# First graph attention of a two-layer GNN: node sums kept in PSUM and moved by ScalarE, one-hots moved to VectorE

## The diff under test

The slots' products are accumulated in PSUM over all slots of a block; ScalarE writes the start value into PSUM and copies the sum out at the end. The blocks are walked twice: 25 runs end at slot 178 at the latest (start value zero), 25 more runs start from what the first walk left in SBUF. Two PSUM buffers hold runs and take turns, so TensorE addresses them by a register; the third is left to the lookups. A run without slots is still copied out and its successor prepared. The one-hots are made by VectorE with one is_equal each, in 10 buffers. 4 lookups run before slot 0 in place of 9, and two of the sum's clearing stores on VectorE and GpSimd are gone.

```diff
@@ vector: slots2 (tables), after the old ones
+                    e.tensor_scalar(run_no[:, :], slot_no[:, :], float(S0), float(NB), ALU.is_ge, ALU.mult).then_inc(*V.inc())
...
+                    e.tensor_scalar(acc_at[:, :], acc_lim[:, :], 1, 10, ALU.bitwise_and, ALU.arith_shift_left).then_inc(*V.inc("run table"))
@@ vector: first_half
-                for _ in largest(0, lambda: ()):
+                for _ in largest(0, one_more):
                     pass
-                e.wait_ge(*V.last())
-                e.memset(acc1[:, 0:3136], 0.0).then_inc(*V.inc("acc clear"))
+                for i in early:
+                    found_b(i)
@@ vector: slots
-            def add_heads(s):
...
-                d = acc1[:, bass.ds(b * W1, W1)].rearrange("p (u w) -> p u w", u=2)
-                e.tensor_tensor(d, d, pbig[RING["slot", s][0]].rearrange("p (u w) -> p u w", u=2)[:, :, 0:260], ALU.add).then_inc(head_add, 1)
             for s in range(NS):
-                r = s % NR
+                r, so = s % NR, s % RO
+                if s >= RO:
+                    e.wait_ge(head_mm, s - RO + 1)
+                for k in range(2):
+                    e.tensor_scalar(ohs[so][:, k, :], iota[:, :], ndl[:, k, s:s + 1], None, ALU.is_equal).then_inc(head_oh, 1)
...
                 e.tensor_tensor(bv, bv, col(exps_ps[:, s % 8, :], 65), ALU.mult).then_inc(head_mul, 1)
-                if s >= 2:
-                    add_heads(s - 2)
-                    for i in AFTER.get(s - 2, ()):
-                        found_b(i)
+                for i in AFTER.get(s - LOOK_LAG, ()) if s >= LOOK_LAG else ():
+                    found_b(i)
@@ lookups: which slot each follows, which PSUM buffer
-            AFTER.setdefault(-1 if i_ < LOOKS_A + 9 else int((i_ - LOOKS_A - 9) * 1.85), []).append(i_)
+            AFTER.setdefault(-1 if i_ < LOOKS_A + 4 else int((i_ - LOOKS_A - 4) * 1.75), []).append(i_)
+        LOOK_LAG = 3
+            u_ = i_ % 3 if i_ < LOOKS_A + len(AFTER[-1]) else 2
@@ scalar
+            def prepare(r):
+                phase, b = divmod(r, NB)
+                i = acc1[:, W1 * b:W1 * (b + 1)].rearrange("p (u w) -> p u w", u=2) if phase else bc(mzero[:, :].rearrange("p (a b) -> p a b", a=1), [P, 2, W1 // 2])
+                e.activation(run_sum(r), i, ACT.Copy).then_inc(acc_ready, 1)
+
             exps(0)
-            for s in range(NS):
...
-                    e.activation(oht[:, k, :], iota[:, :], ACT.Abs, bias=ndl[:, k, s:s + 1]).then_inc(*own.inc())
-                    e.wait_ge(*own.last())
-                    e.activation(oh[:, so, k, :], oht[:, k, :], ACT.Relu, bias=1.0, scale=-1.0).then_inc(head_oh, 1)
-                if s == MARK["less max", 1] + 4:
+            prepare(0)
+            prepare(1)
...
+            for r in range(RUNS):
+                if r % 4 == 0:
+                    e.load(run_regs, run_end[0:1, r:r + 4])
+                e.reg_alu(run_at, run_regs[r % 4], 1, ALU.max)
+                e.wait_ge(head_mm, run_at)
+                b = r % NB
+                e.activation(acc1[:, W1 * b:W1 * (b + 1)].rearrange("p (u w) -> p u w", u=2), run_sum(r), ACT.Copy).then_inc(acc_out, 1)
+                if r + 2 < RUNS:
+                    e.wait_ge(acc_out, r + 1)
+                    prepare(r + 2)
+                if r == NB - 1:
                     exps(1)
@@ tensor: slots
+                if s % 4 == 0:
...
+                    e.load(col_regs, acc_at[k0:k0 + 1, w0:w0 + 4])
+                    e.load(lim_regs, acc_lim[k0:k0 + 1, w0:w0 + 4])
+                e.reg_alu(lim, lim_regs[s % 4], 1, ALU.max)
+                e.wait_ge(acc_ready, lim)
                 e.wait_ge(head_oh, 2 * s + 2)
                 e.wait_ge(head_mul, s + 1)
-                e.wait_ge(*(V("found", 8, before[1]) if before[0] == "look" else (head_add, before[1] + 1)))
+                c = e.snap(col_regs[s % 4], donate=True, min_val=0, max_val=1024)
                 for u in range(2):
                     for k in range(2):
-                        t = e.matmul(pbig[b][:, 512 * u:512 * u + 260], oh[:, so, k, :], hrows[2 * r + k][:, 260 * u:260 * (u + 1)],
-                                     start=(k == 0), stop=(k == 1))
+                        t = e.matmul(ps[:, 512 * u:512 * u + 2048][:, bass.ds(c, 260)], ohs[so][:, k, :], hrows[2 * r + k][:, 260 * u:260 * (u + 1)],
+                                     start=False, stop=True, skip_group_check=True)
                 t.then_inc(head_mm, 1)
@@ gpsimd: gathers
-            e.memset(acc1[:, 3136:6400], 0.0).then_inc(pool_clear, 1)
-            e.wait_ge(*V("leaky", 0))
-            e.memset(acc1[:, 6400:], 0.0).then_inc(pool_clear, 1)
@@ sync: second half's exponentials are written at slot
-            written = min(MARK["less max", 1] + 12, 192)
+            written = S0 + 8
```

More of the change, by code:

```diff
@@ L37 @@
 W1 = 520
+RO = 10
+S0 = 178
+RUNS = 2 * NB
 OT = {8: 3, 1: 4}
@@ L207, in program @@
         srci = mid[:, 2 * J + 1024:].bitcast(I32).rearrange("p (u n) -> p u n", u=2)
-        br = sb("br", [4, P], I32)
+        acc_at = sb("acc_at", [4, P], I32)
+        acc_lim = sb("acc_lim", [4, P], I32)
+        run_endf = sb("run_endf", [1, 64])
+        run_end = sb("run_end", [1, 64], I32)
+        slot_no = sb("slot_no", [4, P])
         cr = sb("cr", [4, P], I32)
@@ L233, in program @@
         oh = sb("oh", [P, 4, 2, P])
-        oht = sb("oht", [P, 2, P])
         exb = sb("exb", [P, 8, 16])
@@ L265, in program, with run_sum @@
         pbig = [ps[:, 1024 * i:1024 * (i + 1)] for i in range(3)]
+        def run_sum(r):
+            return pbig[(r + 1) % 2].rearrange("p (u w) -> p u w", u=2)[:, :, 0:W1 // 2]
         tp = [bank(4), bank(5)]
@@ L342, in program @@
         hrows = [t[:, W1 * k:W1 * (k + 1)] for t in hpair for k in range(2)]
+        run_no = small[0:4, 128:256]
+        ohs = [oh[:, i, :, :] for i in range(4)] + [a4[:, 544 + 256 * i:800 + 256 * i].rearrange("p (k n) -> p k n", k=2) for i in range(RO - 4)]
         foundb = [t.rearrange("p b w -> p (b w)")[:, 0:128] for t in (stat[:, :, :], den[:, :, :])]
@@ L411, in program @@
         pe_look, pe_carry = sem("pe_look"), sem("pe_carry")
-        head_oh, head_mm, head_add, head_mul, head_ex = (sem(n) for n in ("head_oh", "head_mm", "head_add", "head_mul", "head_ex"))
+        head_oh, head_mm, head_mul, head_ex = (sem(n) for n in ("head_oh", "head_mm", "head_mul", "head_ex"))
+        acc_ready, acc_out = sem("acc_ready"), sem("acc_out")
         act_elu, act_heads2 = sem("act_elu"), sem("act_heads2")
-        pool_clear, pool_own = sem("pool_clear"), sem("pool_own")
+        pool_own = sem("pool_own")
         act_own = sem("act_own")
         V = Steps(sem("vector_step"))
-        NCONST = 17
+        NCONST = 18
         NACC = [3 if i == 0 else 2 for i in range(DG)]
@@ L430, in program @@
                         SCALED[number_, name_, o_] = NB // GRP + len(SCALED) + 1
[L432 to L437, removed]
         def vector(e):
-            regs = [e.alloc_register(f"vb{i}") for i in range(4)]
             def plan(sh, n, top, o, ci, name):
@@ L686, in job @@
                     plan(8, 4, NC, 336, 67, "plan2")
+                    e.tensor_scalar(run_endf[:, 0:NB - 1], small[0:1, 65:64 + NB], float(S0), None, ALU.min).then_inc(*V.inc())
+                    e.tensor_copy(run_endf[:, NB:2 * NB - 1], small[0:1, 65:64 + NB]).then_inc(*V.inc())
+                    e.memset(run_endf[:, NB - 1:NB], float(S0)).then_inc(*V.inc())
+                    e.memset(run_endf[:, 2 * NB - 1:64], float(NS)).then_inc(*V.inc())
+                    e.wait_ge(*V.last())
+                    e.tensor_copy(run_end[:, :], run_endf[:, :]).then_inc(*V.inc("run ends"))
                 elif kind == "turned":
@@ L719, in job @@
                     e.wait_ge(pe_prep, PREP[name])
-                    e.tensor_scalar(ndl[:, name[1], :], mp[1][:, :], -1.0, None, ALU.mult).then_inc(*V.inc(name))
+                    e.tensor_copy(ndl[:, name[1], :], mp[1][:, :]).then_inc(*V.inc(name))
                 elif kind == "slots2":
                     e.wait_ge(pe_prep, PREP["slots2"])
-                    e.tensor_copy(br[:, :], mp[1][0:4, 0:P]).then_inc(*V.inc())
+                    e.tensor_scalar(run_no[:, :], slot_no[:, :], float(S0), float(NB), ALU.is_ge, ALU.mult).then_inc(*V.inc())
+                    e.wait_ge(*V.last())
+                    e.scalar_tensor_tensor(out=run_no[:, :], in0=run_no[:, :], scalar=1.0, in1=mp[1][0:4, 0:P], op0=ALU.add, op1=ALU.add).then_inc(*V.inc())
                     e.tensor_copy(cr[:, :], mp[1][0:4, P:2 * P]).then_inc(*V.inc("slots2"))
+                    e.wait_ge(*V.last())
+                    e.tensor_copy(acc_lim[:, :], run_no[:, :]).then_inc(*V.inc())
+                    e.wait_ge(*V.last())
+                    e.tensor_scalar(acc_at[:, :], acc_lim[:, :], 1, 10, ALU.bitwise_and, ALU.arith_shift_left).then_inc(*V.inc("run table"))
             def conv(number, name, o):
@@ L853, in found @@
```

(87 more changed lines are left out.)

## What the kernel has to compute

```python
h = relu(layernorm(x))
feat = (h @ W).reshape(n_nodes, H, D)
e = leaky_relu(el[src] + er[dst], 0.2)
m = segment_max(e, dst)
ex = exp(e - m[dst])
denom = segment_sum(ex, dst)
alpha = ex / denom[dst]
out = segment_sum(alpha[:, :, None] * feat[src], dst)   # n_nodes x 512
```

## The kernel as it stood

| | |
|---|---|
| median of 3 runs | 3177.37 us (3172.44 to 3180.47) |
| profiled execution: time, span | 3176.71 us, 3174.8 us |
| PE, DVE, ACT, POOL busy | 2643.3, 2335.1, 1279.6, 1000.9 us |
| L1715 PE products of the slots (2008 + 1312) | 531.7 + 331.8 us busy |
| L1170 DVE rows times exponentials | 1231 ns each |
| L1158 DVE block sum, x415 | 287.3 us busy, 272.4 us idle before, mostly for PE |
| L1365 + L1367 ACT one-hots, x830 each | 333.3 + 256.9 us busy |
| L1824 POOL gathers, x502 and x328 | 480.7 + 313.6 us busy |

### Its profile

One profiled execution on the slowest core, in us unless ns is written; L12 is line 12 of the kernel. 1 busy time (PEld: TensorE's weight loads), 2 busy tenths in 40 slices (PEclk: granted clock), 3 DMA queues, 4 the chain that ended last, 5 costly groups with the idle time before them and its releaser, 6 DMA issues.

```text
span 3174.8 us, 51543 instructions
## 1 busy us (share of the span) xinstructions
PE 2643.3 (83%) x18059; PEld 1984.4 (63%) x18059; DVE 2335.1 (74%) x3121; ACT 1279.6 (40%) x3089; POOL 1000.9 (32%) x1235
## 2 busy tenths in 40 slices
PE   4777776999989999895989888777777677877999
PEld 2666665545445555794777777555555555776888
DVE  7999997897334444887888788866666666877786
ACT  7888885010001112002444444454545445503343
POOL 3000000012102223005666666566666666001000
PEclk8999999999989999997999999889988988978999
DMA  4444446434467773314666666566666666052453
GB/s 138 186 169 184 171 171 228 151 116 133 148 216 257 259 259 130 106 58 134 200 195 198 191 195 188 174 186 187 189 187 189 185 190 191 23 195 83 147 169 105
DMA packets 311101, 538.20 MB, mean 170 GB/s; under 512 B 108482, under 2 KB 213460, under 8 KB 310596
## 3 DMA queue, kind: packets, MB, share of 16 engines
q1 hardware_dynamic: 241700, 309.63, 29.0%
q0 software_dynamic: 69152, 225.28, 23.5%
HBM read 420.89 MB, written 115.11 MB: 169 GB/s over the span
## 4 chain that ended last, share of the span: by engine, by line
PE 55%; DVE 27%; ACT 5%; another core or an unknown queue 5%; issue 5%; DMA 2%; POOL 1%; DVEq 0%; SPq 0%; ACTq 0%; POOLq 0%
PE ps L1715 20%; PE ps L1496 14%; PE ps L1703 8%; DVE a L586 8%; PE ps L1632 5%; DVE a L581 3%; DVE a L582 3%; PE ps L1400 2%; DVE a L1158 2%; ACT oht L1365 2%; DVE a L830 1%; ACT oh L1367 1%; PE ps L1630 1%; PE ps L1522 1%
## 5 line engine op out<-in xcount | busy, mean ns | idle before, releaser
L1715 PE MATMUL ps<-a,oh 128*128 128x260 f32 x2008 | 531.7, 422 | 133.5 <-ACT oh L1367 62.5
L1824 POOL DMA_INDIRECT a<-t,mid x502 | 480.7, 958 | 438.7 <-DVE cin L940 167.9
L1365 ACT ACTIVATE oht<-iota,mid 128x128 f32<-128x128 f32 x830 | 333.3, 402 | 619.8 <-PE ps L1715 390.8
L1496 PE MATMUL ps<-a 128*128 128x512 f32 x1200 | 554.9, 602 | 13.3 <-DVE a L763 13.3
L1715 PEld LDWEIGHTS ps<-a,oh 128*128 128x128 f32 x2008 | 408.1, 210 | 237.5 <-ACT oh L1367 108.3
L1158 DVE TENSOR_TENSOR a<-a,ps 128x520 f32 x415 | 287.3, 692 | 272.4 <-PE ps L1715 173.1
L1463 PE MATMUL ps<-a 128*128 128x200 bf16 x1568 | 320.2, 255 | 108.4 <-issue 50.3
L1715 PE MATMUL ps<-wts,oh 128*128 128x260 f32 x1312 | 331.8, 407 | 87.9 <-DVE wts L1170 42.0
L1824 POOL DMA_INDIRECT wts<-t,mid x328 | 313.6, 956 | 173.9 <-issue 81.8
L1496 PEld LDWEIGHTS ps<-a 128*128 128x128 f32 x1200 | 218.7, 192 | 221.4 <-issue 215.4
L1715 PEld LDWEIGHTS ps<-wts,oh 128*128 128x128 f32 x1312 | 255.3, 202 | 152.6 <-ACT oh L1367 84.8
(11 more groups left out here) (327 smaller groups left out, 3919.7 us busy)
## 6 DMA issues: line engine op xcount, KB each, us to landing
a<-at_d SPq DMA_DIRECT2D x60, 1280.0 KB, 6.1
at_d<-a SPq DMA_DIRECT2D x49, 800.0 KB, 3.3
mt_d<-a SPq DMA_DIRECT2D x49, 800.0 KB, 4.9
a<-mt_d SPq DMA_DIRECT2D x30, 1280.0 KB
a<-trlo_d SPq DMA_DIRECT2D x49, 512.0 KB
ot_d<-a SPq DMA_DIRECT2D x49, 320.0 KB, 5.7
a<-ot_d SPq DMA_DIRECT2D x49, 256.0 KB, 3.2
a<-t,mid POOLq DMA_INDIRECT x502
```

Of the source, the lines that this page charges most:

```text
L1365: e.activation(oht[:, k, :], iota[:, :], ACT.Abs, bias=ndl[:, k, s:s + 1]).then_inc(*own.inc())
L1496: m = e.matmul(acc[f].rearrange("p (x d) -> p x d", x=8), X[:, hi, P * f:P * (f + 1)], a, start=(hi == 0), stop=end, skip_group_check=True)
L1715: t = e.matmul(pbig[b][:, 512 * u:512 * u + 260], oh[:, so, k, :], hrows[2 * r + k][:, 260 * u:260 * (u + 1)], start=(k == 0), stop=(k == 1))
L1824: e.indirect_dma_start(out=hrows[2 * r + k], out_offset=None, in_=t2, in_offset=bass.IndirectOffsetOnAxis(ap=srci[:, k, s:s + 1], axis=0)) ...
```

## On the chip

The kernel now needs 0.75% more time.

The changed kernel takes 3201.48 us (median of 10 runs, 3196.67 to 3209.42) against 3177.84 us; the ratio is 1.0075, 95% interval 1.0061 to 1.009. It is slower by 24 us where 75 us less was forecast. The work moved as planned: ScalarE fell from 1279.6 to 748.1 us busy, VectorE from 2335.1 to 2259.1 us.

The account below looks back on a forecast made before the run. A ring of short queues was taken to bound the second stretch, GpSimd after the change, and PE the slots beside the lookups. -62 - 32 - 8 + 25 + 2 = -75 us gave 3102 us, 8 times in 10 between 3040 and 3185 us.

Parts of the forecast that it names:

- an empty run costs: At slot 178, about 25 empty runs, two ScalarE copies of about 0.63 us each, plus 3 us exponentials; counted +25 us.
- the pace of the slots behind the lookups: Second stretch, 237 slots: GpSimd would set the pace, about 2.6 in place of 2.86 us a slot, -62 us.
- GpSimd's free spacing of 1.25 us: Second stretch: gathers follow each other by 1.25 us where nothing holds them, 2.50 us a slot.
- a ring of short queues: Second stretch: 4 one-hot and 3 PSUM buffers, where one engine's pause stops all, held the kernel at 2.86 us a slot.
- 32 us beside the lookups: Beside the lookups: PE, at 90%, is the bound; 178 slots go from 3.03 to 2.85 us, -32 us.
- the start: Ahead of the slots: five lookups fewer and the clearing gone, -8 us.
- register work: On PE, in the slots: new register loads and addresses, counted as 2 us.
- A one-hot on VectorE: VectorE's slot work: two one-hots, at most 427 ns each, by a quarter of the columns perhaps 180 ns.
- The slower side: PE's unhidden register work, waits and addresses: 0.35 us a slot, 145 us, about 3245 us; slower by over 0.3%: chance 0.19.

## Afterwards

### Why the prediction was wrong

**What was measured, and its cause.** The change made the kernel 24 us slower (3201.48 against 3177.84 us) by one stop of 31 us. Between the two walks 24 runs without slots are copied out of PSUM and their successors prepared on ScalarE, with the exponentials among them, while TensorE stands still for 31.1 us; GpSimd's gathers, which set the pace of the whole stage, stand still for 30.7 us with it. With the two walks made one, and the exponentials behind its tenth run, the kernel took 3174.63 us, 0.999 of the kernel before. The gains that were to pay for the stop did not come, since the slots' pace is set by GpSimd's gathers and the change does not touch them.

**Right: that an empty run costs, and how much ScalarE does.** The forecast had 25 runs of two copies of 0.63 us and 3 us of exponentials, 35 us; the trace has 24 runs of 1.16 us and 2.89 us, 31 us. The forecast hid 10 us behind gathers that would fill ten buffers meanwhile, and booked 25 us. The buffers were nearly all full, since TensorE ran nine slots behind, and 29.5 us came through.

**Wrong, and the step that failed: the pace of the slots behind the lookups.** The forecast took GpSimd's free spacing of 1.25 us, twice a slot, as what gathers can do, and put the difference to the measured 2.86 us a slot (70 gathers in 100 us) down to a ring of short queues, one-hot buffers and PSUM buffers, in which one engine's pause stops all. Deeper queues were to bring 2.6 us a slot, 62 us in all. The changed kernel took 2.88 us a slot from slot 200 to 400, against 2.89 us in the kernel before: the 62 us did not come. The 1.25 us is the median, not the cost. With the pauses that come after every ten gathers or so in the kernel before, and after every twelve or so in the changed one, a gather takes 1.45 us and 1.44 us on the mean, which is the measured pace of both kernels. It does not wait for a buffer: there the product that frees it had ended at least 1.4 us before every gather in the kernel before, and at least 7.0 us before in the changed one. Four runs show the rest. With every second gather left out, the changed kernel and the kernel before both took 2865 us, at 1.75 and 1.82 us a slot. With half of TensorE's products left out the pace stayed at 2.85 us. With rows of half the length it was 2.92 us while the traffic fell from 187 to 95 GB/s. So the work taken off VectorE and ScalarE was off the path, and the gain in the ring, 0.07 us a slot, appeared only with half the gathers left out. Why the gathers pause is not shown. The Trainium skill, "DMA: Bandwidth & Descriptors", section "SWDGE vs HWDGE vs iDMA", says that a GpSimd core computes the descriptors of such transfers in software before a DMA engine moves a byte. The runs agree in so far as halving the length of the rows did not make a gather cheaper.

The sign to read was in the profile before: 70 gathers in 100 us. A queue that is paced by its consumer also shows waits for the consumer, and in the kernel before, from 1750 to 2750 us, the profile puts 155 us of idle time of VectorE's sum, 289 us of ScalarE's one-hots and 122 us of GpSimd down to TensorE. Since everything waited for everything, the waits alone could not name the pace.

**Wrong: 32 us beside the lookups.** TensorE was busy 90% there, was taken for the bound, and was to go from 3.03 to 2.85 us a slot. From slot 20 to 165 the kernel before took 3.00 us a slot and the changed one 3.11 us, 15 us more in all. With half of TensorE's products left out the changed kernel took 3.02 us, with half the gathers left out 2.58 us, so TensorE was not the bound there either. A gather started within 0.7 us of the product that freed its buffer, as one does that waited for it, in 15 of 146 slots before and in 8 after; beyond the usual 0.3 us between gathers these stops held 12 and 25 us, so they were fewer and longer. In the changed kernel VectorE is idle 108 us ahead of its work on the lookups between 1500 and 1900 us, against 46 us before; the lookups have a single PSUM buffer there and are taken three slots late in place of two. That this is why the stops got longer and the stretch slower was not tested.

**Right: the start, and a little at the end.** Five fewer lookups ahead of the slots and no clearing brought 8.5 us at slot 10, where 8 were forecast. They were lost again beside the lookups. Behind slot 400 4 us come back (27 us apart there, 24 at the end).

**Right that register work is no matter, wrong in a size.** TensorE's register loads and addresses were given 2 us, and a price of 145 us for them was the forecast's main way to a slower kernel. With one walk in place of two the kernel, with all of them in it, is level with the kernel before. With half the gathers left out, where TensorE is busy all the time, the changed kernel is still the faster one by 0.07 us a slot. A one-hot on VectorE takes 293 ns where 180 ns was estimated; it is off the path.

Put together: -8.5 us at the start, +15.3 us to slot 165, -5.7 us to slot 185, +29.5 us in the walk, -3.4 us to slot 400 and -3.6 us behind it make +23.6 us. The range ended at 3185 us and missed, since all its gains but the 8 us at the start were booked on stretches that another engine paced. The slower side was in the forecast, but by TensorE's register work, which was not the cause.

### What to carry to other kernels

Divide the count of the feeding operation by the time of the stage, pauses included, before anything is booked on a deeper queue or a lighter engine; a free spacing between two operations is a floor that the mean may never reach. The quickest test of a feed is to leave half of it out: if both versions then need over a third less time a slot, as here, the feed set it in both. Compare the pace stretch by stretch for this, and not the whole times, in which a gain and a stop can cancel. A schedule that walks all cases twice for the sake of a fixed place in the program pays for every empty case on the engine in between; the fixed work can stand inside one walk instead, where its wait holds nobody up.

### What the runs showed of the hardware

TensorE, GpSimd and SyncE slow down together, again and again, while gathers come at full rate. In the changed kernel, behind the lookups, single matmuls stand 1.4 to 2.1 us apart for about 4 us, without a wait that the profile shows, and GpSimd then pauses, for 2.58 us here. In the same 4 us register steps of SyncE last 0.7 us, where their median is 0.03 us. From 2110 to 2650 us 18% of these steps take over 0.4 us in the changed kernel and 26% in the kernel before; with half the gathers left out, from 2010 to 2350 us, none does. The timeline of TensorE, then of GpSimd:

```profile
2267.76 6.30 PE L1750 MATMUL ps<-a,oh 128*128 128x260 f32 x28
2274.14 0.47 PE L1750 MATMUL ps<-a 128*128 128x260 f32 x1
2276.23 0.38 PE L1750 MATMUL ps<-a 128*128 128x260 f32 x1 [1.62 <-issue]
2278.33 4.98 PE L1750 MATMUL ps<-a 128*128 128x260 f32 x10 [1.72 <-issue]
...
2275.84 0.95 POOL L1860 DMA_INDIRECT wts<-t,mid  x1 [0.30 <-issue]
2279.37 0.95 POOL L1860 DMA_INDIRECT a<-t,mid  x1 [2.58 <-remote]
```

The granted clock falls to half (1.2 GHz) at the end of such a pause, as these windows of the changed kernel show:

```profile
2274.00:2278.00 4.00, 0.91 (x3) 0.56 (x3) 2.85 (x7) 0.00 (x0) 2.18 (x3) 0.99 0.76 212
2278.00:2284.00 6.00, 5.55 (x13) 3.90 (x13) 2.54 (x6) 1.21 (x2) 3.72 (x4) 0.50 0.50 141
```

TensorE did 0.91 us of work in the 4 us ahead of the fall. The Trainium skill, "TensorE: Matmul & The Clock Gate", section "HAM oscillation — how this bites in real kernels", describes a clock that drops again and again when matmuls pause between bursts, and the trace agrees: with half the gathers there is no pause and the clock stays at 1.00. So the low clock here goes with the pauses. The pauses hang on the number of gathers and not on their bytes, and with half the gathers TensorE is free of them. A greater load on the other engines does not bring them: with half the gathers left out these work through a slot in 1.75 us in place of 2.88 us, without pauses. By what way a gather on GpSimd holds up the other engines is left open.
